# A conditioned Mamba block: out_proj with channels on the partitions, its gate on ScalarE, and half an input term on GpSimd

**Profiler page.** How to read it: one execution, slowest core, us unless ns; L and a number is a source line. 1 busy time by engine, 2 the same in 40 slices (tenths; PEclk the granted TensorE clock), 3 DMA queues, 4 the chain that set the end, 5 groups by cost and what they waited for, 6 DMA issues and landing times.

```text
span 3696.6 us, 60353 instructions
## 1 busy us (share of the span) xinstructions
PE 3111.3 (84%) x18424; PEld 2016.5 (55%) x18424; DVE 3452.3 (93%) x2706; ACT 2865.2 (78%) x6127; POOL 3239.0 (88%) x1668
## 2 busy tenths in 40 slices
PE   7788888888888888888888888888888888888866
PEld 4555555555555555555555555555555555555534
DVE  0699999999999999999999999999999999999997
ACT  6777777787777787777787777787777787778766
POOL 0689998999999998998999999998998999989996
PEclk9999999999999999999999999999999999999987
DMA  4233333333333333333333333333333333333331
GB/s 169 101 112 118 124 124 117 124 124 113 126 122 116 125 124 111 125 123 116 124 122 114 125 121 118 125 124 112 124 124 117 124 126 111 129 108 122 120 122 64
DMA packets 203847, 442.80 MB, mean 120 GB/s; under 512 B 18721, under 2 KB 106017, under 8 KB 203522
## 3 DMA queue, kind: packets, MB, share of 16 engines
q1 hardware_dynamic: 203522, 438.75, 34.9%
HBM read 353.62 MB, written 85.07 MB: 119 GB/s over the span
## 4 chain that ended last, share of the span: by engine, by line
POOL 54%; issue 26%; DVE 12%; PE 4%; ACT 2%; POOLq 1%; DMA 1%; SPq 0%; DVEq 0%; ACTq 0%
POOL h L888 38%; POOL dbu L897 9%; DVE h L781 5%; POOL dtx L903 4%; DVE ps_dbu L771 2%; DVE h L794 2%; POOL x_res L919 2%; DVE h L808 2%; PE ps_cvdt L433 1%; ACT dec L677 1%; POOLq L240 1%; PE ps_zo L513 1%; PE ps_in L419 1%; PE ps_sum L499 1%; PE ps_in L446 0%
## 5 line engine op out<-in xcount | busy, mean ns | idle before, releaser
L888 POOL TENSOR_TENSOR h<-h,c_bc 128x1024 f32<-128x1024 f32 x1024 | 2408.6, 2359 | 317.1 <-DVE h L794 256.5
L677 ACT ACTIVATE dec<-rep,a_neg 128x256 f32<-128x256 f32 x3072 | 1282.8, 495 | 249.4 <-DVE h L781 247.9
L781 DVE TENSOR_TENSOR_SCAN h<-dec,ps_dbu 128x1024 f32<-128x1024 f32 x512 | 1168.3, 2282 | 27.8
L499 PE MATMUL ps_sum<-h,fold 128*32 128x256 f32 x8192 | 668.1, 398 | 499.3 <-POOL h L888 494.3
L771 DVE TENSOR_TENSOR ps_dbu<-rep,ps_b 128x1024 f32<-128x1024 f32 x768 | 943.8, 1229 | 33.1 <-DMA rep<-dtx_rows 2.8
L690 ACT ACTIVATE ps_dbu<-rep,a_neg 128x256 f32<-128x256 f32 x1024 | 447.3, 468 | 397.7 <-DVE h L794 396.5
L499 PEld LDWEIGHTS ps_sum<-h,fold 128*32 128x32 f32 x8192 | 162.5, 109 | 889.4 <-POOL h L888 797.7
L794 DVE TENSOR_TENSOR_SCAN h<-dec,ps_dbu 128x512 f32<-128x512 f32 x512 | 595.4, 1204 | 14.7 <-issue 1.1
L897 POOL TENSOR_TENSOR dbu<-rep,b_bc 128x1024 f32<-128x1024 f32 x256 | 605.9, 2367 | 1.7 <-DMA b_bc<-bc_rows 1.7
L808 DVE TENSOR_TENSOR_SCAN h<-ps_dbu,dbu 128x512 f32<-128x512 f32 x512 | 592.8, 1199 | 5.0 <-ACT ps_dbu L690 5.0
L482 PE MATMUL ps_zo<-xz,w_in 128*128 128x256 f32 x2048 | 535.8, 407 | 40.8 <-issue 23.9
(11 more groups left out here) (80 smaller groups left out, 2003.2 us busy)
## 6 DMA issues: line engine op xcount, KB each, us to landing
rep<-dtx_rows SPq DMA_DIRECT2D x512, 512.0 KB, 4.3
dtx_rows<-dtx SPq DMA_DIRECT2D x512, 128.0 KB
x_ln<-x SPq DMA_DIRECT2D x32, 512.0 KB, 6.4
c_bc<-bc_rows SPq DMA_DIRECT2D x128, 128.0 KB, 4.3
x_res<-x SPq DMA_DIRECT2D x32, 512.0 KB, 7.7
gate<-gate_rows SPq DMA_DIRECT2D x32, 512.0 KB, 5.5
out<-x_res SPq DMA_DIRECT2D x32, 512.0 KB, 5.9
w_in<-in_wt SPq DMA_DIRECT2D x2, 2048.0 KB, 16.0
```

Source lines behind the costliest of these rows:

```text
L499: last = nc.tensor.matmul(ps_y[j * CB:(j + 1) * CB, a * T:(a + 1) * T], fold[:, :], h[:, i % NH, j, :], start=False, stop=(n == QN - 1))
L677: last = nc.scalar.activation(dec[:, n, j, :], rep[:, k, 0, j, :], ACT.Exp, scale=a_neg[:, 2 * m + k, j, n:n + 1])
L781: v.tensor_tensor_scan(h[:, n, :, :].rearrange("p c t -> p (c t)"), dec[:, n, :, :].rearrange("p c t -> p (c t)"), ps_dbu[:, :], 0.0, ALU. ...
L888: nc.gpsimd.tensor_tensor(hb, hb, c_bc[:, n, :][:, None, :].to_broadcast([P, NB, T]), ALU.mult).then_inc(s_hc, 1)
```

**Old kernel.**

- median of 3 runs: 3696.65 us
- the profiled execution's own time: 3698.47 us
- its span: 3696.6 us
- VectorE (DVE) busy: 3452.3 us, 93%
- GpSimd (POOL) busy: 3239.0 us, 88%
- TensorE (PE) busy: 3111.3 us, 84%
- ScalarE (ACT) busy: 2865.2 us, 78%
- chain that ended last, by engine: POOL 54%, issue 26%, DVE 12%, PE 4%
- mean granted TensorE clock: 0.972 of full speed

**Reference program.**

```python
ada = silu(c) @ ada_w.T + ada_b
shift, scale, gate = split(ada, 3)                  # each (64, 512)
xn = layernorm(x, ln_g, ln_b) * (1 + scale) + shift
x_in, z = split(xn @ in_proj_w.T)                   # each (64, 128, 1024)
u = silu(causal_conv4(x_in) + conv_b)
dt_r, B, C = split(u @ x_proj_w.T)                  # 64, 16, 16 columns
dt = softplus(dt_r @ dt_proj_w.T + dt_proj_b)
A = -exp(A_log)
for t in range(128):                                # for each channel, 16 states
    h = h * exp(dt[t] * A) + (dt[t] * u[t]) * B[t]
    y[t] = sum_over_states(h * C[t])
y = (y + u * D_param) * silu(z)
out = x + gate * (y @ out_proj_w.T)
```

**Patch.** out_proj gets the weights as the stationary operand, so that its result has 128 output channels on the partitions and the 256 columns of the group along the free dimension; all 16 recorded matmuls of a piece stand together, ahead of the sum of unit 3. ScalarE multiplies the piece by the gate, one column per batch row (2 activations of 128x128), TensorE transposes it back (2 transposes, after the sum of unit 5), and VectorE adds it to x. The gate is transposed once at the start instead of going through DRAM, and the load of the gate for each group goes. GpSimd loses the addition of x and gets half of the third input term of k = 1; the decays that meet this half are written to the PSUM bank that the shorter input term of VectorE leaves free.

```diff
...
@@ -293,17 +292,13 @@
 
                 need(eng, s_dbu_last, NC * g)
                 need(eng, s_cst, 16 * g + 16)
-                rows = bc_dram[par, 0:N].rearrange("(q n) t -> q n t", q=Q)[:, QN - 1, :]
-                eng.dma_start(b_bc[:, :], rows[None].to_broadcast([CB, Q, T])).then_inc(s_bl, 16)
+                for i in (0, 1):
+                    rows = bc_dram[par, 0:N].rearrange("(q n) t -> q n t", q=Q)[:, QN - 2 + i, :]
+                    eng.dma_start(b_bc[:, i, :], rows[None].to_broadcast([CB, Q, T])).then_inc(s_bl, 16)
 
             def load_residual(g, par):
                 need(eng, s_out, 16 * (g - 1))
                 eng.dma_start(x_res[:, par, :, :], x_g[g]).then_inc(s_xrl, 16)
-
-            def load_gate(g):
-                need(eng, s_og, NP * g)
-                eng.dma_start(gate[:, :, :].rearrange("p b d -> p (b d)"),
-                              gate_g[g][None, :].to_broadcast([P, BG * D])).then_inc(s_gl, 16)
 
             def store_out(g, par):
                 need(eng, s_res, NP * (g + 1))
...
@@ -351,17 +343,13 @@
             eng.dma_start(w_dt[RB:RB + 1, :], dt_b).then_inc(s_late, 16)
             eng.dma_start(w_in[:, :, DI:2 * DI], in_rows[:, :, DI:2 * DI]).then_inc(s_win[1], 16)
             eng.dma_start(w_out[:, :, :], out_wt.rearrange("(k p) e -> p k e", p=P)).then_inc(s_wout, 16)
-            eng.wait_ge(s_gate_row, 1)
-            eng.dma_start(gate_dram, gate_rows).then_inc(s_gate_st, 16)
-            eng.wait_ge(s_gate_st, 16)
             eng.wait_ge(s_mod, 2)
+            eng.wait_ge(s_gate, 1)
 
             def step(g, par, m):
                 if m == 0 and exists(g):
                     load_c(g, par, 2)
                     load_c(g, par, 3)
-                if m == 0 and exists(g - 1):
-                    load_gate(g - 1)
                 if m == 2 and exists(g):
                     load_residual(g, par)
                 item(g, par, m, 1, spread, 0, 0)
@@ -472,11 +460,12 @@
                 M = NP * g + m
                 if begins(g) and m == 0 and a == 0:
                     pe.wait_ge(s_win[1], 16)
+                    pe.wait_ge(s_gate, 1)
                 if m == 0 and a == 0:
                     need(pe, s_xz, g + 1)
                 if a == 0:
                     need(pe, s_sz, M)
-                    need(pe, s_og, M - NP)
+                    need(pe, s_res, M - NP)
                 e = 2 * m + a
                 for k in range(KD):
                     last = nc.tensor.matmul(ps_z[:, a * T:(a + 1) * T], w_in[:, k, DI + e * P:DI + (e + 1) * P],
@@ -500,21 +489,25 @@
                                             h[:, i % NH, j, :], start=False, stop=(n == QN - 1))
                 last.then_inc(s_y, 1)
 
-            def out_proj(g, par, m, part):
-
-                b, half = divmod(m, 2)
-                if part == 0:
-                    need(pe, s_yz, NP * (g + 1))
-                    need(pe, s_sz, all_of(NP * (g + 1) + m + 1, NP * G))
-                    need(pe, s_og, NP * g + m)
-                if begins(g) and m == 0 and part == 0:
+            def out_proj(g, par, m):
+
+                need(pe, s_yz, NP * (g + 1))
+                need(pe, s_sz, all_of(NP * (g + 1) + m + 1, NP * G))
+                need(pe, s_res, NP * g + m)
+                if begins(g) and m == 0:
                     pe.wait_ge(s_wout, 16)
-                for c in range(part * NP, (part + 1) * NP):
-                    last = nc.tensor.matmul(ps_zo[:, 0:HD], yz[:, par, c, b * S:(b + 1) * S],
-                                            w_out[:, c, half * HD:(half + 1) * HD],
+                for c in range(NC):
+                    last = nc.tensor.matmul(ps_zo[:, 0:T], w_out[:, c, m * P:(m + 1) * P], yz[:, par, c, :],
                                             start=(c == 0), stop=(c == NC - 1))
-                if part == 1:
-                    last.then_inc(s_oc, 1)
+                last.then_inc(s_oc, 1)
+
+            def rows_of_out(g, m):
+
+                need(pe, s_og, BG * (NP * g + m + 1))
+                for b in range(BG):
+                    last = nc.tensor.transpose(ps_zo[:, T + b * S:T + (b + 1) * S], og[:, b * S:(b + 1) * S],
+                                               ident[:, :])
+                last.then_inc(s_ot, 1)
 
 
             pe.wait_ge(s_csilu, 1)
@@ -530,6 +523,11 @@
                 last = nc.tensor.transpose(ps_cv[:, m * B:(m + 1) * B], ada_rows[:, m * P:(m + 1) * P],
                                            ident[0:B, 0:B])
             last.then_inc(s_ada_tr, 1)
+            pe.wait_ge(s_ada_row, 3)
+            for m in range(KD):
+                last = nc.tensor.transpose(ps_zo[:, m * B:(m + 1) * B], ada_rows[:, 2 * D + m * P:2 * D + (m + 1) * P],
+                                           ident[0:B, 0:B])
+            last.then_inc(s_gate_tr, 1)
             pe.wait_ge(s_taps, 2)
             pe.wait_ge(s_padded, 1)
 
@@ -543,16 +541,16 @@
                 item(g, par, m, 0, sum_states, 2)
                 item(g, par, m, 7, in_proj_x, 1)
                 item(g, par, m, 2, dt_proj)
+                if exists(g - 1):
+                    out_proj(g - 1, 1 - par, m)
                 item(g, par, m, 0, sum_states, 3)
-                if exists(g - 1):
-                    out_proj(g - 1, 1 - par, m, 0)
                 item(g, par, m, 0, skip, 1)
                 item(g, par, m, 0, sum_states, 4)
-                if exists(g - 1):
-                    out_proj(g - 1, 1 - par, m, 1)
                 if m == 3 and exists(g + 1):
                     spread_b(g + 1, 1 - par, 0)
                 item(g, par, m, 0, sum_states, 5)
+                if exists(g - 1):
+                    rows_of_out(g - 1, m)
                 item(g, par, m, 7, convolve, 0)
                 if m == 0 and exists(g + 2):
                     transposes(g + 2, 0)
@@ -673,10 +671,26 @@
                 if n == 0:
                     need(act, s_rep_dt[k], 16 * (NP * g + m + 1))
                 need(act, s_scan, QN * (s - 1) + n + 1)
-                for j in range(NB):
+                for j in range(NB // 2 if k == 1 and n == QN - 2 else NB):
                     last = nc.scalar.activation(dec[:, n, j, :], rep[:, k, 0, j, :], ACT.Exp,
                                                 scale=a_neg[:, 2 * m + k, j, n:n + 1])
                 last.then_inc(s_dec, 1)
+
+            def third_decays(g, par, m):
+
+                s = NC * g + 2 * m + 1
+                need(act, s_scan, QN * s + QN - 2)
+                for j in range(NB // 2, NB):
+                    last = nc.scalar.activation(ps_dbu[:, j * T:(j + 1) * T], rep[:, 1, 0, j, :], ACT.Exp,
+                                                scale=a_neg[:, 2 * m + 1, j, QN - 2:QN - 1])
+                last.then_inc(s_dec_third, 1)
+
+            def apply_gate(g, m):
+                need(act, s_oc, NP * g + m + 1)
+                need(act, s_ot, NP * g + m)
+                for b in range(BG):
+                    nc.scalar.activation(og[:, b * S:(b + 1) * S], ps_zo[:, b * S:(b + 1) * S], ACT.Copy,
+                                         scale=mod_col(gate_t, m, g, b)).then_inc(s_og, 1)
 
             def last_decays(g, par, m, k):
 
...
@@ -737,6 +751,9 @@
                 item(g, par, m, 7, conv_input)
                 item(g, par, m, 2, softplus)
                 item(g, par, m, 1, decays, 0, 0)
+                item(g, par, m, 0, third_decays)
+                if exists(g - 1):
+                    apply_gate(g - 1, m)
                 item(g, par, m, 0, last_decays, 1)
                 item(g, par, m, 1, decays, 0, 1)
                 item(g, par, m, 1, decays, 0, 2)
@@ -768,9 +785,10 @@
                 if m == 0 and k == 0 and n % HN == 0:
                     need(dve, s_bgen, 2 * g + n // HN + 1)
                 need(dve, s_scan, QN * s + n)
-                v.tensor_tensor(ps_dbu[:, :].rearrange("p (c t) -> p c t", c=NB),
-                                rep[:, k, 1, :, :],
-                                ps_b[:, n * T:(n + 1) * T][:, None, :].to_broadcast([P, NB, T]),
+                nb = NB // 2 if k == 1 and n == QN - 2 else NB
+                v.tensor_tensor(ps_dbu[:, 0:nb * T].rearrange("p (c t) -> p c t", c=nb),
+                                rep[:, k, 1, 0:nb, :],
+                                ps_b[:, n * T:(n + 1) * T][:, None, :].to_broadcast([P, nb, T]),
                                 ALU.mult).then_inc(s_dbu, 1)
 
             def scan_unit(g, par, m, k, n):
@@ -791,10 +809,16 @@
                     need(dve, s_dbu, ND * s + n + 1)
                     need(dve, s_dec, ND * s + n + 1)
                     need(dve, s_y, QN * s + n - NH + 1)
-                v.tensor_tensor_scan(h[:, n, js, :].rearrange("p c t -> p (c t)"),
-                                     dec[:, n, js, :].rearrange("p c t -> p (c t)"),
-                                     ps_dbu[:, half * 2 * T:(half + 1) * 2 * T], 0.0,
```

(95 more changed lines are left out.)

**Outcome.** Run time went up by 1.5%.

The changed kernel takes 3753.2 us (median of four runs, 3747.18 to 3756.06) against 3695.8 us before: a ratio of 1.0154, with a 95% interval of 1.0136 to 1.0171. It is slower by 57 us. The profiled execution took 3753.05 us, with a span of 3751.2 us.

A forecast was written before the change was run, and what follows sets the result against it. VectorE was taken to bound the steady state; its 69 us gain, mostly lost to a once-per-group wait, left 9 us over 32 groups, less about 5 us at the end: about -4 us, so 3692 us, range 3650 to 3716 us.

The forecast's parts named there:

- VectorE's shorter step: On VectorE, halving one of six input terms takes 0.54 us off each 27.44 us step, about 69 us over 128 steps.
- The chain without slack in one step of each group: TensorE, step m = 1, sums of unit 5 to 7: start 0.95 us later, transposes add 0.4 us, VectorE arrives 0.54 us earlier.
- The failed step: VectorE's gated y waits about 1.9 us more for TensorE once per group, leaving a gain of 0.27 us per group.
- the other steps' chains stay hidden: In steps other than m = 1, TensorE's chain is shorter by x_proj's 3.8 us and stays hidden.
- the forecast's own way to a slower time: Late sums hold VectorE in a second step per group, 1 us more: 32 us lost, near 3724 us; slower overall 0.27.
- The term put at nothing: ScalarE has about 2 us of idle time where the moved decays and the gate go.
- The end: The last group's four pieces pass once more through ScalarE and TensorE in series, about 5 us in all.

**Why the prediction was wrong.**

The forecast was 3692 us, with a range from 3650 to 3716; 3753.2 us was measured. The main cause is that TensorE's sums over the states come too late for VectorE, which needs the last of them (unit 7) for the gated y: its waits for them grew by 81.3 us, and moving one half of the convolution out of the chain of TensorE's work ahead of that sum brought the kernel to 3674.5 us. A pause of ScalarE at the head of its loop adds 34.8 us of waits. Against them stand 63.7 us of work that VectorE lost and 14.7 us of waits at the loop's head that only the kernel before has.

- **VectorE's shorter step: right.** The forecast took 0.54 us off a step of 27.44 us. An undisturbed step after the change, from 2036.16 to 2063.08 us, takes 26.92 us. With that half of the convolution moved and ScalarE's loop placed elsewhere the kernel takes 3628.9 us, 69 us less than before, and VectorE is busy for 68.5 us less, as 128 steps of 0.54 us give.
- **The chain without slack in one step of each group: right at full clock, and sized a little high.** It was said that in the step with x_proj GpSimd's half term delays the sum of unit 5, the transposes lengthen the chain, and VectorE's wait grows by 1.9 us, 61 us over 32 groups. With TensorE's idle stretch ahead of that sum filled, so that the clock stays up, each group waits 1.9 us where 0.28 us stood before: 1.6 us more, 52.3 us in all.
- **The failed step: "The wait grows by about 1.9 us once per group", and with it that the other steps' chains stay hidden.** The wait grew by 81.3 us, 2.5 us per group. The forecast took TensorE's work at its old durations. But out_proj had been in two parts around the sum of unit 4; the change puts it together ahead of the sum of unit 3, and GpSimd is later, so TensorE stands idle for 1.67 us ahead of the sum of unit 5. In part of the groups the granted clock then falls, and the half convolution takes 3.35 us instead of 2.0: the wait is 3.55 us there, and waits of 0.4 to 0.7 us appear in a second step, which was the forecast's own way to a slower time, in 11 groups instead of all and smaller than its 1 us. Filling the idle stretch with transposes of no use took 29.0 us off these waits and 34 us off the time.
- **The term put at nothing: ScalarE's pause at the loop's head.** It was said that ScalarE has about 2 us of idle time for the moved decays and the gate. Inside the step that held. But the pause of about 3.8 us at each of 12 jumps back was not in the sum. Placing the loop elsewhere in instruction memory, with no other edit, removed it and 41 us. Why the loop fell badly in the changed kernel is not settled: the kernel with the new out_proj alone has a loop only two instructions shorter and pauses once.
- **A wait that the forecast did not see.** It took each step of the kernel before to be without a gap. At 11 of the 12 jumps back of its loop VectorE waits 1.0 to 1.6 us for the softplus, 14.7 us in all, behind a pause of TensorE. The changed kernel has neither, so these 14.7 us hide a part of what it loses.
- **The end: right.** The last pieces of the result wait 22.5 us against 17.3 us, 5 us more, as forecast.

The two parts of the change do not cost the same alone: the new out_proj by itself takes 3699.0 us (no difference), the half input term by itself 3712.0 us (16 us slower). In the new out_proj's time the 14.7 us of waits at the loop's head are gone as well. The half term brings both the gain and the late sum. With it alone TensorE stands idle for 1.68 us too, but ahead of the sum of unit 4, with a part of out_proj behind it, and the wait stays at 1.9 us; out_proj's new place brings the idle stretch directly ahead of the chain. ScalarE's pause at every jump came only with the two together.

**What to carry to other kernels.**

When the busiest engine is given less work, look for the one place in the period where it already waits a fraction of a microsecond for another engine: what lies on that chain gives the gain back, and moving a piece of it into the idle time just ahead can win it again. After any reordering, look at the clock behind each new idle stretch of TensorE, and at the first instruction behind each jump back for idle time put down to "issue".

**What the runs showed of the hardware.**

A stretch of 1.67 us without matmuls, in a stream where TensorE is busy for 85% of the span, was followed by a granted clock of 0.60 on average over the next 4.2 us; with the stretch filled, the same place ran at 1.00. The Trainium skill, "TensorE: Matmul & The Clock Gate", Part 1, states that the clock has two levels, a half and the full one; the stretch fits a mix of both, and a half convolution at 3.35 us one that ran mostly at half. An idle stretch of about the same length, 1.70 us ahead of the sum of unit 1, was not followed by such a fall in the kernel before (none of 42 between 290 and 3300 us), and the one ahead of the sum of unit 5 in 41 of 75; what tells them apart was not tried.

A jump back in a loop with a prefetch hint cost 3.2 to 4.5 us of pause on one engine, and which engine is hit moved with the code: ScalarE in the changed kernel, TensorE in the kernel before (3.3 to 3.8 us at 11 of 12 jumps). There dt_proj and the softplus came later by it, and VectorE waited for them:

```profile
1903.76 3.78 PE L482 MATMUL ps_zo<-xz,w_in 128*128 128x256 f32 x8 [3.84 <-issue]
...
1919.24 0.69 DVE L761 SCALAR_TENSOR_TENSOR dtx<-ps_cvdt,sp 128x512 f32<-128x512 f32 x1 [1.62 <-ACT sp L668]
```

In the other group of each repeat, which no jump precedes, TensorE has no pause at this place and VectorE does not wait. VectorE's list of waits in the kernel before from 300 to 3300 us has these waits together:

```profile
DVE dtx L761 <- ACT sp L668: 14.7, 11, 1.6
```

Behind that pause the eight matmuls took 3.78 us instead of 1.99, at a granted clock of 0.50. The Trainium skill, "Runtime: NRT & Kernel Launch", Instruction fetch mechanics, states that instructions come in blocks of 256 and that a taken branch whose target is not in the two blocks held forces a fetch before execution goes on. ScalarE's pause agrees, as it went with the place of the loop alone (46.1 us to none); that the blocks' bounds decide it was not shown.
